# Adaln attention with a mixture of experts: results of the experts added by the scatters into two rows per token

## The chip, the cores and the metric

The kernel runs on one core of a Trainium2 chip. The metric is the device time of one execution in microseconds (us). Four engines compute: TensorE (PE in the profile, PEld for its weight loads), VectorE (DVE), ScalarE (ACT) and GpSimd (POOL). SyncE (SP) only issues transfers; GpSimd issues the indirect ones. Each engine works through its own queue in order, and engines wait for each other with semaphores.

## The reference, cut to what matters

x has 1024 tokens of 256 numbers. One attention layer with modulated layer norm comes first, then a mixture of 32 experts, of which each token uses 4:

```python
h = _layernorm(x) * (1 + ca) + sa
x = x + ga * attention(h)                      # causal, one head of 256
h = _layernorm(x) * (1 + cb) + sb
scores = sigmoid(h @ gate_w.T); sc = scores + gate_bias
# 4 groups of 8 experts: the 2 groups with the largest sum of their two best, then the 4 best experts in them
topk_w = scores[topk_idx] / (sum + 1e-20)
buf[flat_e, slot] = h[token]                   # 64 slots per expert
ob = (silu(buf @ w1) * (buf @ w3)) @ w2        # per expert
y = ob[flat_e, slot]                           # 0 where a token found no slot
out = (y.reshape(n, K, H) * topk_w * 2.0).sum(1) + shared(h)
x = x + gb * out
```

## The kernel before, in words

The whole kernel is one program with every engine's order of work written out by hand, in one block per engine. The 1024 tokens are NT = 8 tiles of 128. Up to about 80 us the tiles go through attention and the second layer norm. From about 60 us the routing runs in three batches of tiles (`BATCHES`), mostly on VectorE: `route_scores`, `route_choose`, `route_names` (L937, the names of the four chosen experts as numbers), `route_hot` (a one-hot of token, expert and rank), `route_mask`, `place_products` and `place_slots` (the slot of each token in its expert). ScalarE's `hot_values` (L613) multiplies the one-hot with the token's number and with its rank, and TensorE's `map_slots` (L1488) turns that into two tables over the slots: which token lies in a slot, and with which rank. VectorE's `slot_index` (L992) makes the indices for gather and scatter from them. Meanwhile TensorE computes the shared expert, in parts between the routing products.

The 32 experts have 64 slots each. Two experts make one transfer r (`PAIRS` = 16, 128 slots); two transfers make one group g (`EGROUPS` = 8). GpSimd's queue holds all indirect transfers: `gather` (L462) reads the token rows (288 numbers: 256 and 32 scores) from the DRAM table `token_rows` for transfer r; `give_back` (L470) scatters the results of transfer r to the DRAM table `results`. It issues the gathers of groups 0 to 6, then scatters 0 and 1, gathers 14 and 15, and then the other scatters. An empty slot's index points beyond the table and that row isn't moved. The scatter of r waits for `ob_done` > r, VectorE's evacuation of that transfer.

TensorE works group by group: `turn_slots` (transposes the gathered rows; waits for the gathers), `expert_up`, `turn_hid`, `expert_down`. ScalarE and VectorE evacuate between them; VectorE's `expert_evac` (L1116) scales the result and puts it into one of four buffers `ob`. The buffer of group g is used again by group g + 4, once the scatters of group g have landed (semaphores `returned`).

`results` has 4 rows per token, one for each rank, cleared early by one 4 MB transfer (L373). Only transfers 0 to 12 (`BACK` = 13) go through it. The last three come back by one-hot products: VectorE builds the matrices `back` and `back_first`, and TensorE's `return_first` and `return_last` multiply them with the result buffers. When all scatters have landed, SP loads the 8 tiles of `results` (512 KB each, the first and the last in halves; L398 to L403), VectorE (`add_ranks`, `add_rank`) adds the four ranks of tiles 0 to 3 and 6 and one rank of 7, TensorE (`add_ranks`, L1620) adds the ranks of 4, 5 and the rest of 7 with products by the identity, VectorE adds everything to `base`, and SP stores the tiles.

Lines that answer to this in the profile: L465 gathers, L474 scatters, L1123 evacuation of results, L400, L402 and L403 loads of results, L351 stores, L944 names, L951 one-hot, L913 and L935 MAX8, L620 rank values, L1497 slot tables, L1542 `turn_slots`, L1615 `return_last`, L1187 additions to `base`, L448 and L450 GpSimd's additions early in the kernel.

Of the kernel before, what the change touches and what calls it, by code (L numbers as in the profile page):

```python
# [19 lines left out]
P = 128  # L20
# [10 lines left out]
TOPK = 4  # L31
# [8 lines left out]
def adaln_attention_moe(nc, x, qkv, o_proj, gamma, beta, gate_w, gate_bias, w1, w2, w3,  # L40
# [14 lines left out]
    BACK = PAIRS - 3  # L55
# [7 lines left out]
    results_d = nc.dram_tensor("results", (N * TOPK, H), F32).ap()  # L63
    rows_tiles = rows_d[0:N].rearrange("(i p) h -> p i h", p=P)
    results_rows = results_d.rearrange("(i p k) h -> p i (k h)", p=P, k=TOPK)

    with ExitStack() as ctx:
# [89 lines left out]
        back_first = w13_sb[:, 16:18].rearrange("p e w k f -> p (e w k f)").rearrange("p (t q) -> p t q", t=NT)  # L157
        yin = [w13_sb[:, 2 * i:2 * i + 2].rearrange("p e w k f -> p (e w k f)") for i in range(NT)]
# [34 lines left out]
        names = sb("names", [P, TB, TOPK], F16)  # L193
# [19 lines left out]
        y_rest_loaded = {i: sem(f"y_rest_loaded{i}") for i in (0, NT - 1)}  # L213
        out_stored = sem("out_stored")
        returned = [sem(f"returned{b}") for b in range(4)]
# [72 lines left out]
        back_first_done = sem("back_first_done")  # L288
# [28 lines left out]
        SUM_ORDER = [0, 1, 2, 3, 6, 4, 5, 7]  # L317
        STORE_ORDER = [0, 1, 2, 3, 4, 6, 5, 7]
        ON_DVE = (0, 1, 2, 3, 6)
# [5 lines left out]
        newt2 = sb("newt2", [P, NT])  # L325
# [23 lines left out]
        def store(sp, n, i):  # L349
            sp.wait_ge(final_done, n + 1)  # L350
            sp.dma_start(out_d[:, i, :], base[:, i, :]).then_inc(out_stored, 16)  # L351

        @block.sync
        def _(sp):
# [16 lines left out]
            z = prob[:, :, :].rearrange("p b n -> p (b n)")  # L371
            sp.dma_start(rows_d[N:N + 1, :], z[0:1, 0:ROW]).then_inc(rows_stored, 16)
            sp.dma_start(results_d.rearrange("(p a) c -> p (a c)", p=P).rearrange("p (b n) -> p b n", n=N),  # L373
                         z[:, 0:N].unsqueeze(1).to_broadcast([P, 8, N])).then_inc(results_zeroed, 16)
# [3 lines left out]
            w = E // 4  # L378
            for g in range(4):
                e = slice(w * g, w * g + w)  # L380
                if g == 3:
                    sp.wait_ge(mod_mm, 3)
                    sp.wait_ge(wvo_mm, 1)
                    sp.wait_ge(qT_mm, 2)
                for what, w_d in enumerate((w1, w3)):
                    sp.dma_start(w13_sb[:, e, what], w_d[e].rearrange("e (p k) f -> p e (k f)", k=KT)
                                 .rearrange("p e (k f) -> p e k f", k=KT)).then_inc(experts_loaded[g], 16)
                sp.dma_start(w2_sb[:, e], w2[e].rearrange("e p n -> p e n")).then_inc(experts_loaded[g], 16)
# [7 lines left out]
            for b in range(4):  # L396
                sp.wait_ge(returned[b], 16 * sum(r // 2 % 4 == b for r in range(BACK)))
            for i in range(NT):  # L398
                if 0 < i < NT - 1:
                    sp.dma_start(yin[i], results_rows[:, i, :]).then_inc(y_loaded[i], 16)  # L400
                else:
                    sp.dma_start(yin[i][:, 0:2 * H], results_rows[:, i, 0:2 * H]).then_inc(y_loaded[i], 16)  # L402
                    sp.dma_start(yin[i][:, 2 * H:], results_rows[:, i, 2 * H:]).then_inc(y_rest_loaded[i], 16)  # L403
            for n, i in enumerate(STORE_ORDER):
                store(sp, n, i)
# [3 lines left out]
        def _(pool):  # L409
# [24 lines left out]
            g.iota(iota_i[:, 0:E], [[1, E]], base=1, channel_multiplier=0).then_inc(consts, 1)  # L434
            g.iota(iota_i[:, 32:32 + P], [[1, P]], base=0, channel_multiplier=0).then_inc(consts, 1)
            g.iota(iota_i[:, 160:160 + NT], [[P, NT]], base=-N, channel_multiplier=1).then_inc(consts, 1)
            pool.wait_ge(consts, 12)
            g.tensor_copy(enum[:, :, :], iota_i[:, 0:E].unsqueeze(2).to_broadcast([P, E, TOPK])).then_inc(consts, 1)
            g.tensor_copy(count_f[:, :], iota_i[:, 32:32 + P]).then_inc(consts, 1)
            g.tensor_copy(token_no[:, :], iota_i[:, 160:160 + NT]).then_inc(consts, 1)  # L440

# [20 lines left out]
            def gather(g):  # L462

                for r in (2 * g, 2 * g + 1):
                    nc.gpsimd.indirect_dma_start(  # L465
                        out=slot_in[:, r, :], out_offset=None, in_=rows_d,
                        in_offset=bass.IndirectOffsetOnAxis(ap=gather_idx[:, r:r + 1], axis=0),
                        bounds_check=N, oob_is_err=False).then_inc(gathered[g], 16)

            def give_back(g):  # L470

                for r in range(2 * g, min(2 * g + 2, BACK)):
                    pool.wait_ge(ob_done, r + 1)
                    nc.gpsimd.indirect_dma_start(  # L474
                        out=results_d, out_offset=bass.IndirectOffsetOnAxis(ap=res_idx[:, r:r + 1], axis=0),
                        in_=ob[g % 4][:, (r % 2) * H:(r % 2 + 1) * H], in_offset=None,
                        bounds_check=N * TOPK - 1, oob_is_err=False).then_inc(returned[g % 4], 16)

            AHEAD = 6
            for g in range(EGROUPS):  # L480
                gather(g)
                if g == AHEAD:
                    pool.wait_ge(results_zeroed, 16)
                    pool.wait_ge(ridx_done, 1)
                if g >= AHEAD:
                    give_back(g - AHEAD)
            for g in range(EGROUPS - AHEAD, (BACK + 1) // 2):
                give_back(g)

        @block.scalar  # L490
        def _(act):
# [200 lines left out]
            act.wait_ge(consts, 16)  # L692
# [40 lines left out]
        def _(dve):  # L733
# [203 lines left out]
            def route_names(b):  # L937
# [6 lines left out]
                step(v.tensor_scalar(names[:, 0:n, :], idx8[:, 0:n, 0:TOPK], 1.0, None, ALU.add))  # L944

            def route_hot(b):
# [5 lines left out]
                                names[:, 0:n, :].unsqueeze(2).to_broadcast(shape), ALU.is_equal).then_inc(hot_done, 1)  # L952
# [11 lines left out]
            def score_sums():  # L964

                dve.wait_ge(mask_done, len(BATCHES))
                chain(v.tensor_tensor(picked, mask_bf[:, :, :], score, ALU.mult))
# [13 lines left out]
            def place_slots(b):  # L981
# [3 lines left out]
                dve.wait_ge(consts, 16)  # L985
# [6 lines left out]
            def slot_index():  # L992
# [10 lines left out]
                v.scalar_tensor_tensor(out=res_idx[:, :], in0=slot_token[:, :], scalar=float(TOPK),  # L1003
                                       in1=slot_rank[:, :], op0=ALU.mult, op1=ALU.add).then_inc(ridx_done, 1)
# [37 lines left out]
            dve.wait_ge(consts, 15)  # L1042
# [57 lines left out]
            def scores_of_slots(g):  # L1100

                for side in range(2):
                    half = slice(CAP * side, CAP * side + CAP)
                    step(v.tensor_copy(slot_score[half, 2 * g:2 * g + 2],
                                       slot_flat[half, (2 * g) * (ROW + 2) + H + side::ROW + 2][:, 0:2]))
# [21 lines left out]
            def back_map(i):  # L1127

                for r in range(2):
                    last = v.tensor_scalar(back[:, r, i, :], count_f[:, :], float(P * i),  # L1130
                                           slot_token[:, BACK + 1 + r:BACK + 2 + r], ALU.add, ALU.is_equal)
                last.then_inc(back_done, 1)

            def back_map_first(i):

                v.tensor_scalar(back_first[:, i, :], count_f[:, :], float(P * i),
                                slot_token[:, BACK:BACK + 1], ALU.add, ALU.is_equal).then_inc(back_first_done, 1)

            slot_evac(0)
            shared_add(1)  # L1140
            for g in range(EGROUPS - 1):
# [11 lines left out]
                elif g >= 5:  # L1153
                    for i in range(4 * g - 20, 4 * g - 16):
                        back_map_first(i)
            scores_of_slots(EGROUPS - 1)
            expert_evac(EGROUPS - 2)
            expert_hid(EGROUPS - 1)
# [5 lines left out]
            def add_rank(i, k):  # L1164

                dve.wait_ge(y_loaded[i], 16)
                chain(v.scalar_tensor_tensor(out=base[:, i, :], in0=yin[i][:, H * k:H * k + H], scalar=scale2[:, i:i + 1],
                                             in1=base[:, i, :], op0=ALU.mult, op1=ALU.add))

            def add_ranks(i):  # L1170

                if i == 0:
                    add_rank(i, 0)
                    add_rank(i, 1)
                    dve.wait_ge(y_rest_loaded[i], 16)
                    chain(v.tensor_tensor(yin[i][:, 0:H], yin[i][:, 2 * H:3 * H], yin[i][:, 3 * H:4 * H], ALU.add))
                else:
                    dve.wait_ge(y_loaded[i], 16)
                    chain(v.tensor_tensor(yin[i][:, 0:2 * H], yin[i][:, 0:2 * H], yin[i][:, 2 * H:4 * H], ALU.add))
                    chain(v.tensor_tensor(yin[i][:, 0:H], yin[i][:, 0:H], yin[i][:, H:2 * H], ALU.add))  # L1180
# [3 lines left out]
            def add_sums(i):  # L1184

                dve.wait_ge(sum_mm, SUM_ORDER.index(i) + 1)
                last = v.scalar_tensor_tensor(out=base[:, i, :], in0=SUM_BANK[i][:, 0:H], scalar=scale2[:, i:i + 1],  # L1187
# [490 lines left out]
```

## Time and profile before

| what | us |
|---|---|
| median of 3 runs (lowest to highest) | 156.09 (155.84 to 157.12) |
| the profiled execution, its own time | 156.59 |
| span of that execution in the trace | 154.8 |
| TensorE busy | 145.5 |
| VectorE busy | 109.9 |
| ScalarE busy | 64.6 |
| GpSimd busy | 47.4 |

The profile shows one execution. Times in its rows count from the start of its span. "Idle before <- releaser" is the time that an engine stood still before an instruction, and what ended it. TensorE's granted clock is 0.9 or more of full speed in all forty slices of the span.

### The profile page before, as it was taken

How to read it: one execution, taken by the hardware profiler on the slowest of the kernel's cores; microseconds unless marked ns; L12 is line 12 of the kernel's file. 1: busy time of each engine (PE TensorE's matmuls, PEld its weight loads, DVE VectorE, ACT ScalarE, POOL GpSimd, SP SyncE). 2: the span in 40 equal slices, each digit the busy share in tenths (PEclk: the TensorE clock that was granted, in tenths of full speed). 3: DMA queues.
4: the chain of work that ended last, by engine and by line, in shares of the span. 5: the costliest groups of instructions: out<-in, count | busy, mean ns of one | idle time of the engine just before them, and what ended most of it. 6: DMA issues, size and time to landing. Idle time of an engine off the chain costs nothing.

```text
span 154.8 us, 2665 instructions
## 1 busy us (share of the span) xinstructions
PE 145.5 (94%) x865; PEld 105.3 (68%) x865; DVE 109.9 (71%) x388; ACT 64.6 (42%) x171; POOL 47.4 (31%) x68
## 2 busy tenths in 40 slices
PE   0999999999999999999999999999999999999892
PEld 0966566856655676579787888875566665588671
DVE  2529899788788558869965895344788878356984
ACT  3154684169413542774986993012333442100000
POOL 8400001519922000000000001777777776500000
PEclk9999999999999999999999999999999999999999
DMA  4999999999999999300200300344452312148993
GB/s 103 317 386 307 421 422 392 354 348 348 349 348 347 350 348 351 135 0 4 76 0 0 114 4 2 82 111 116 110 127 70 89 44 81 58 156 316 413 358 118
DMA packets 21904, 31.27 MB, mean 202 GB/s; under 512 B 2017, under 2 KB 17927, under 8 KB 21890
## 3 DMA queue, kind: packets, MB, share of 16 engines
q1 hardware_dynamic: 20498, 27.71, 52.1%
q0 software_dynamic: 1392, 3.39, 8.6%
q8 instruction: 7, 0.11, 0.3%
q14 instruction: 7, 0.06, 0.1%
HBM read 23.65 MB, written 8.13 MB: 205 GB/s over the span
## 4 chain that ended last, share of the span: by engine, by line
PE 65%; DMA 14%; DVE 6%; SPq 5%; ACT 4%; issue 3%; POOL 1%; DVEq 0%; POOLq 0%
PE bank L1221 10%; PE bank L1558 9%; PE score_pair L1221 8%; DMA w_sb<-in_L_wmod_dram 7%; PE bank L1364 6%; DMA w_sb<-results 6%; PE score_pair L1416 6%; PE score_pair L1342 4%; PE score_pair L1338 4%; PE bank L1416 4%; PE bank L1580 3%; PE score_pair L1542 2%; PE bank L1351 2%; SPq L400 2%; DMA results<-arena,res_idx 2%
## 5 line engine op out<-in xcount | busy, mean ns | idle before, releaser
L465 POOL DMA_INDIRECT arena<-token_rows,gather_idx x16 | 16.3, 1018 | 49.9 <-DVE gather_idx L997 45.3
L1558 PE MATMUL bank<-w_sb,arena 128*64 128x256 f32 x128 | 17.0, 387 | 0.0
L1364 PE MATMUL bank<-arena 128*128 128x256 f32 x56 | 13.8, 383 | 0.4 <-issue 0.4
L448 POOL TENSOR_TENSOR base<-aT,mod 128x256 f32<-128x256 f32 x8 | 5.9, 732 | 25.3 <-DVE aT L810 20.5
L474 POOL DMA_INDIRECT results<-arena,res_idx x11 | 11.1, 1006 | 4.0 <-issue 2.1
L1558 PEld LDWEIGHTS bank<-w_sb,arena 128*64 128x64 f32 x128 | 8.3, 136 | 5.2 <-issue 2.0
L1364 PEld LDWEIGHTS bank<-arena 128*128 128x128 f32 x56 | 10.0, 190 | 2.5 <-issue 1.5
L560 ACT ACTIVATE prob<-score_pair,nmax 128x128 f32<-128x128 f32 (+7 forms) x8 | 5.9, 740 | 12.6 <-DVE nmax L881 12.6
L1338 PE MATMUL score_pair<-arena 128*128 128x512 f32 (+3 forms) x24 | 9.9, 493 | 0.3 <-issue 0.3
L1342 PE MATMUL score_pair<-arena 128*128 128x512 f32 (+3 forms) x24 | 10.1, 504 | 0.0
L596 ACT ACTIVATE h2T<-bank,modc 128x128 f32<-128x128 f32 x16 | 6.5, 454 | 5.9 <-PE bank L1372 5.9
L1233 PE MATMUL score_pair<-ones_bf,ident_bf 128*128 128x128 bf16 x46 | 5.1, 313 | 3.9 <-POOL ident_bf L420 3.9
L1580 PE MATMUL bank<-w_sb,prob 128*64 128x256 f32 x64 | 8.3, 381 | 0.0
L709 ACT ACTIVATE arena<-score_pair,modc 128x256 f32<-128x256 f32 x8 | 4.5, 563 | 9.1 <-PE score_pair L1542 8.7
L716 ACT COPY prob<-score_pair 128x256 f32<-128x256 f32 x8 | 3.0, 372 | 12.5 <-PE score_pair L1571 12.5
L1221 PE MATMUL bank<-arena 128*128 128x256 f32 x32 | 7.5, 382 | 0.0
L1233 PEld LDWEIGHTS score_pair<-ones_bf,ident_bf 128*128 128x128 bf16 x46 | 4.8, 149 | 3.9 <-POOL ident_bf L420 3.9
L880 DVE TENSOR_REDUCE bmax<-score_pair 128x1 f32<-128x128 f32 (+7 forms) x8 | 6.0, 748 | 2.0 <-PE score_pair L1342 2.0
L512 ACT ACTIVATE lnv<-mv,eps 128x1 f32<-128x1 f32 (+1 forms) x9 | 2.6, 290 | 11.4 <-DVE mv L765 10.8
L1221 PE MATMUL score_pair<-arena,w_sb 128*128 128x512 f32 x16 | 7.2, 596 | 0.0
L1112 DVE TENSOR_TENSOR h2T<-h2T,bank 128x256 f32<-128x256 f32 x8 | 3.4, 421 | 4.6 <-ACT h2T L728 4.6
L1221 PEld LDWEIGHTS bank<-arena 128*128 128x128 f32 x32 | 5.8, 190 | 0.7
(210 smaller groups left out, 337.7 us busy)
## 6 DMA issues: line engine op xcount, KB each, us to landing
w_sb<-in_L_ffn_w_dram SPq DMA_DIRECT2D x12, 1024.0 KB, 12.3
results<-prob SPq DMA_DIRECT2D x1, 4096.0 KB, 16.3
w_sb<-results SPq DMA_DIRECT2D x6, 512.0 KB, 8.0
token_rows<-rows SPq DMA_DIRECT2D x8, 144.0 KB
xin<-in_L_attn_x_dram SPq DMA_DIRECT2D x4, 256.0 KB, 5.2
w_sb<-in_L_wmod_dram SPq DMA_DIRECT2D x1, 1024.0 KB, 10.2
w_sb<-results SPq DMA_DIRECT2D x4, 256.0 KB, 6.1
out_dram<-base SPq DMA_DIRECT2D x8, 128.0 KB, 2.7
```

The source lines that it names most:

```text
L465: nc.gpsimd.indirect_dma_start(out=slot_in[:, r, :], out_offset=None, in_=rows_d, in_offset=bass.IndirectOffsetOnAxis(ap=gather_idx[:, r:r ...
L474: nc.gpsimd.indirect_dma_start(out=results_d, out_offset=bass.IndirectOffsetOnAxis(ap=res_idx[:, r:r + 1], axis=0), in_=ob[g % 4][:, (r % ...
L596: last = a.activation(h2T[:, k, P * i:P * i + P], ring_bank(f"x{i}")[:, P * k:P * k + P], ACT.Identity, bias=modc[:, 1, k:k + 1], scale=mo ...
L880: chain(v.tensor_reduce(bmax[:, i:i + 1], score_pair[i % 2][:, 0:n], AX_X, ALU.max))
L1221: last = t.matmul(dst, lhsT, rhs, start=(n == 0), stop=(n == len(terms) - 1))
L1233: t.matmul(bank[1][:, 0:P], ident_bf[:, :], ones_bf[:, :], start=True, stop=True)
L1338: t.matmul(dst[:, 0:w], qT[:, 0, P * i:P * i + P], xnT[:, 0, 512 * b:512 * b + w], start=True, stop=False)
L1342: last = t.matmul(dst[:, 0:w], qT[:, 1, P * i:P * i + P], xnT[:, 1, 512 * b:512 * b + w], start=False, stop=True)
L1364: last = t.matmul(PV_BANK[i][:, 0:H], probT[:, i % 2, j, :], vo[:, j, :], start=(j == 0), stop=(j == i))
L1416: last = t.matmul(SH_BANK[key][:, 256 * c:256 * c + 256], w[:, k, P * ft:P * ft + P], h2T[:, k, 512 * half + 256 * c:512 * half + 256 * c ...
L1558: last = t.matmul(bank[4 + g % 2][CAP * side:CAP * side + CAP, 2 * F * r:2 * F * r + 2 * F], slotT[:, k, CAP * e:CAP * e + CAP], w13_sb[:, ...
L1580: last = t.matmul(bank[6 + g % 2][CAP * side:CAP * side + CAP, H * r:H * r + H], hidT[:, g % 2, r, CAP * side:CAP * side + CAP], w2_sb[:, ...
```

## The change

The table `results` gets 2 rows per token in place of 4, and 256 spare rows. The scatters add to what lies there. So that one scatter never holds two results for one row, the experts are put in another order: position 4i + g holds expert i of routing group g, and the loads of the weights follow it, in transfers of 4 experts (24 in place of 12, the same bytes). The names of a token's four experts are sorted by position, so that its ranks alternate between the two rows; an empty slot goes to a spare row. Since an add must not meet another one on the same row, scatters 1 to 4 wait until the scatter before has landed, and later ones until the one before the last has. GpSimd issues 12 gathers, and then the last four gathers one by one behind scatters 0 to 3. Transfers 0 to 13 go through the table, 14 and 15 come back by one-hot products (`back_first` and its products are gone). SP loads 8 tiles of 256 KB; GpSimd adds the two halves of tiles 0 to 5, TensorE those of 6 and 7. In the last group TensorE does both upward products before `expert_down` of group 6, and VectorE does `expert_hid` of group 7 before the evacuation of group 6.

```diff
-    BACK = PAIRS - 3
+    BACK = PAIRS - 2
+    HALVES = 2
...
-    results_d = nc.dram_tensor("results", (N * TOPK, H), F32).ap()
+    results_d = nc.dram_tensor("results", (N * HALVES + 2 * P, H), F32).ap()
...
-            for b in range(4):
-                sp.wait_ge(returned[b], 16 * sum(r // 2 % 4 == b for r in range(BACK)))
+            sp.wait_ge(returned[BACK - 2], 16)
+            sp.wait_ge(returned[BACK - 1], 16)
             for i in range(NT):
...
+                sp.dma_start(yin[i], results_rows[:, i, :]).then_inc(y_loaded[i], 16)
...
+            def give_back(r):
+
+                pool.wait_ge(ob_done, r + 1)
+                if 1 <= r <= 4:
+                    pool.wait_ge(returned[r - 1], 16)
+                elif r > 4:
+                    pool.wait_ge(returned[r - 2], 16)
+                nc.gpsimd.indirect_dma_start(
+                    out=results_d, out_offset=bass.IndirectOffsetOnAxis(ap=res_idx[:, r:r + 1], axis=0),
+                    in_=ob[r // 2 % 4][:, (r % 2) * H:(r % 2 + 1) * H], in_offset=None,
+                    bounds_check=N * HALVES + 2 * P - 1, oob_is_err=True, compute_op=ALU.add)\
+                  .then_inc(returned[r], 16)
+
+            AHEAD = 12
+            for r in range(AHEAD):
+                gather(r)
+            pool.wait_ge(results_zeroed, 16)
+            pool.wait_ge(ridx_done, 1)
+            for r in range(BACK):
+                give_back(r)
+                if AHEAD + r < PAIRS:
+                    gather(AHEAD + r)
+
+            for i in range(NT - len(ON_PE)):
+                pool.wait_ge(y_loaded[i], 16)
+                g.tensor_tensor(yin[i][:, 0:H], yin[i][:, 0:H], yin[i][:, H:2 * H], ALU.add).then_inc(y_summed, 1)
...
-                for k in range(TOPK):
-                    last = a.activation(hot_val[:, 1, first:first + n, :, k], hot[:, first:first + n, :, k], ACT.Copy,
-                                        scale=float(k))
+                for half in range(HALVES):
+                    last = a.activation(hot_val[:, 1, first:first + n, :, half::HALVES],
+                                        hot[:, first:first + n, :, half::HALVES], ACT.Copy, scale=float(half))
...
-                step(v.tensor_scalar(names[:, 0:n, :], idx8[:, 0:n, 0:TOPK], 1.0, None, ALU.add))
+                e = idx8[:, 0:n, 0:TOPK]
+                chain(v.tensor_scalar(key_part[:, 0:n, :], e, EG - 1, None, ALU.bitwise_and))
+                chain(v.scalar_tensor_tensor(out=keys[:, 0:n, 0:TOPK], in0=key_part[:, 0:n, :], scalar=float(E - 1),
+                                             in1=e, op0=ALU.mult, op1=ALU.add))
+                for t in range(n):
+                    step(v.max(names[:, t, :], keys[:, t, :]))
...
-                v.scalar_tensor_tensor(out=res_idx[:, :], in0=slot_token[:, :], scalar=float(TOPK),
-                                       in1=slot_rank[:, :], op0=ALU.mult, op1=ALU.add).then_inc(ridx_done, 1)
+                step(v.scalar_tensor_tensor(out=junk, in0=slot_token[:, :], scalar=float(N),
+                                            in1=junk_no, op0=ALU.is_ge, op1=ALU.mult))
+                chain(v.scalar_tensor_tensor(out=slot_row, in0=slot_token[:, :], scalar=float(HALVES),
+                                             in1=slot_rank[:, :], op0=ALU.mult, op1=ALU.add))
+                v.tensor_tensor(res_idx[:, :], slot_row, junk, ALU.add).then_inc(ridx_done, 1)
...
                 dve.wait_ge(down_mm, g + 1)
                 if g >= 4:
-                    dve.wait_ge(returned[g % 4], 16 * 2 * (g // 4))
+                    dve.wait_ge(returned[2 * g - 8], 16)
+                    dve.wait_ge(returned[2 * g - 7], 16)
...
             scores_of_slots(EGROUPS - 1)
+            expert_hid(EGROUPS - 1)
             expert_evac(EGROUPS - 2)
-            expert_hid(EGROUPS - 1)
             expert_evac(EGROUPS - 1)
...
+            add_sums(0)
+            add_sums(1)
             for i in range(4):
...
+                add_halves(i)
+                add_sums(i + 2)
+            add_halves(4)
+            add_halves(5)
             add_sums(6)
...
             expert_up(last_g, 0)
+            expert_up(last_g, 1)
             expert_down(last_g - 1)
-            expert_up(last_g, 1)
+            turn_hid(last_g)
             shared_down(3, (0,))
-            turn_hid(last_g)
+            expert_down(last_g)
             shared_down(3, (1,))
-            expert_down(last_g)
```

## Rows read from the trace of the kernel before

**Rows 1.** The page: busy time of the engines (us, share of span), GpSimd's DMA queue (packets, MB).

```profile
PE 145.5 (94%) x865; PEld 105.3 (68%) x865; DVE 109.9 (71%) x388; ACT 64.6 (42%) x171; POOL 47.4 (31%) x68
...
q0 software_dynamic: 1392, 3.39, 8.6%
```

**Rows 2.** Chain of waits near its end: start us, us, what.

```profile
132.24 0.98 POOL results L474
...
133.53 2.42 DMA results<-arena,res_idx
...
136.08 0.32 SPq L402
```

**Rows 3.** VectorE in order of time, last batch's routing: start, us, engine, line, operation.

```profile
86.94 0.91 DVE L913 MAX8 g_top<-r_sc 128x8 f32<-128x8 f32 x12
...
90.32 0.17 DVE L944 TENSOR_SCALAR names<-idx 128x12 f16<-128x12 uint32 x1
90.52 0.36 DVE L951 TENSOR_TENSOR hot<-enum,names 128x384 f16<-128x384 f16 x1
...
93.27 0.56 DVE L989 TENSOR_TENSOR xin<-xin,pk 128x768 f16<-128x768 f16 x1
```

**Rows 4.** VectorE's idle time (in brackets, with releaser) behind the first two batches.

```profile
66.86 1.23 DVE L880 TENSOR_REDUCE bmax<-score_pair 128x1 f32<-128x1024 f32 x1 [0.90 <-PE score_pair L1342]
...
79.94 0.48 DVE L889 SCALAR_TENSOR_TENSOR base<-score_pair,rinv,base 128x256 f32<-128x256 f32 x1 [1.01 <-PE score_pair L1364]
```

**Rows 5.** ScalarE in order of time: the first exp, and the last batch's rank values.

```profile
29.77 0.37 ACT L560 ACTIVATE prob<-score_pair,nmax 128x128 f32<-128x128 f32 x1 [4.42 <-DVE nmax L881]
...
91.81 1.05 ACT L620 ACTIVATE mod<-hot 128x96 f16<-128x96 f16 x4
```

**Rows 6.** DMA issues: the clearing of the results (KB, us to landing).

```profile
results<-prob SPq DMA_DIRECT2D x1, 4096.0 KB, 16.3
```

**Rows 7.** GpSimd's queue in order of time.

```profile
96.00 1.24 POOL L465 DMA_INDIRECT arena<-token_rows,gather_idx  x1 [45.30 <-DVE gather_idx L997]
...
130.88 1.06 POOL L474 DMA_INDIRECT results<-arena,res_idx  x1 [0.95 <-DVE arena L1123]
...
133.53 0.98 POOL L474 DMA_INDIRECT results<-arena,res_idx  x1 [0.30 <-issue]
```

**Rows 8.** GpSimd's sequencer (POOLq), windows 94 to 96.5 and 130 to 130.5 us: durations, starts.

```profile
L465 POOLq MOVE  x3: 29/29/29, 95.1 to 96.3; - x3
...
L474 POOLq MOVE  x1: 29/29/29, 130.1 to 130.1; - x1
```

**Rows 9.** From issue to landing, of the gathers (L465), then of the scatters (L474).

```profile
DMA to landing us min/median/max: 2.9/3.3/4.5
...
DMA to landing us min/median/max: 2.1/2.4/3.1
```

**Rows 10.** GB/s in 40 slices of 0.05 us: 97 to 99 us (first gather), 134 to 136 us (last scatter).

```profile
GB/s 0 0 0 0 0 0 0 0 0 0 0 0 0 0 0 0 0 0 276 369 184 184 369 184 369 0 369 369 185 92 0 0 0 0 0 0 0 0 0 0
...
GB/s 328 246 82 0 0 0 0 0 0 0 0 0 0 0 0 0 0 0 0 0 0 410 328 410 164 573 328 246 164 0 0 0 0 0 0 0 0 0 0 0
```

**Rows 11.** In order of time: first evacuation, turn_slots(7), one tile of return_last.

```profile
111.86 0.88 DVE L1123 SCALAR_TENSOR_TENSOR arena<-bank,slot_score,mod 128x256 f32<-128x256 f32 x2
...
126.72 0.60 PE L1542 MATMUL score_pair<-ident,arena 128*128 128x128 f32 x4
...
140.06 1.03 PE L1615 MATMUL bank<-aT,xin 128*128 128x256 f32 x4
```

**Rows 12.** DMA: issues in 136 to 138 us; SP's queue in 136.9 to 144.1 us (packets, MB).

```profile
w_sb<-results SPq DMA_DIRECT2D x2, 256.0 KB, 2.9
...
q1 hardware_dynamic: 733, 2.17, 84.6%
```

**Rows 13.** GpSimd's early additions (ns min/median/max); VectorE's last addition.

```profile
L450 POOL TENSOR_TENSOR base<-base,xin x8: 721/724/735, 27.3 to 42.5; 128x256 f32<-128x256 f32 x8
...
152.13 0.48 DVE L1187 SCALAR_TENSOR_TENSOR base<-score_pair,scale,base 128x256 f32<-128x256 f32 x1
```

More of the change, by code:

```diff
@@ L394, in _ @@
                     sp.dma_start(rows_tiles[:, i, :], rows[:, i, :]).then_inc(rows_stored, 16)
-            for b in range(4):
-                sp.wait_ge(returned[b], 16 * sum(r // 2 % 4 == b for r in range(BACK)))
+            sp.wait_ge(returned[BACK - 2], 16)
+            sp.wait_ge(returned[BACK - 1], 16)
             for i in range(NT):
[L399 to L405, printed above, removed]
+                sp.dma_start(yin[i], results_rows[:, i, :]).then_inc(y_loaded[i], 16)
+            for i in range(NT):
+                store(sp, i)
             sp.wait_ge(out_stored, 16 * NT)
@@ L460, in _ @@
             pool.wait_ge(gidx_done, 1)
[L462 to L488, printed above, removed]
+            def gather(r):
+                nc.gpsimd.indirect_dma_start(
+                    out=slot_in[:, r, :], out_offset=None, in_=rows_d,
+                    in_offset=bass.IndirectOffsetOnAxis(ap=gather_idx[:, r:r + 1], axis=0),
+                    bounds_check=N, oob_is_err=False).then_inc(gathered[r // 2], 16)
@@ L691, in _ @@
             gate_exp(2)
-            act.wait_ge(consts, 16)
+            act.wait_ge(consts, 19)
             hot_values(0)
@@ L1162, in _, with add_sums @@
             dve.wait_ge(scale_done, 1)
[L1164 to L1176, printed above, removed]
-                else:
-                    dve.wait_ge(y_loaded[i], 16)
-                    chain(v.tensor_tensor(yin[i][:, 0:2 * H], yin[i][:, 0:2 * H], yin[i][:, 2 * H:4 * H], ALU.add))
-                    chain(v.tensor_tensor(yin[i][:, 0:H], yin[i][:, 0:H], yin[i][:, H:2 * H], ALU.add))
+            def add_sums(i):
+                dve.wait_ge(sum_mm, i + 1)
+                last = v.scalar_tensor_tensor(out=base[:, i, :], in0=SUM_BANK[i][:, 0:H], scalar=scale2[:, i:i + 1],
+                                              in1=base[:, i, :], op0=ALU.mult, op1=ALU.add)
+                if i in ON_PE:
+                    last.then_inc(final_done, 1)
+                else:
+                    step(last)
@@ L1614, in return_last, with add_halves @@
                 for r in range(2):
-                    last = t.matmul(SUM_BANK[i][:, 0:H], back[:, r, i, :], ob[3][:, H * r:H * r + H], start=False,
-                                    stop=(i in ON_DVE and r == 1))
-                if i in ON_DVE:
+                    last = t.matmul(SUM_BANK[i][:, 0:H], back[:, r, i, :], ob[3][:, H * r:H * r + H], start=(r == 0),
+                                    stop=(i not in ON_PE and r == 1))
+                if i not in ON_PE:
                     last.then_inc(sum_mm, 1)
-            def add_ranks(i, first=0):
+            def add_halves(i):
@@ L1622, in add_ranks @@
                 pe.wait_ge(y_loaded[i], 16)
-                for k in range(first, TOPK):
-                    if i == NT - 1 and k == 2:
-                        pe.wait_ge(y_rest_loaded[i], 16)
+                for k in range(HALVES):
                     last = t.matmul(SUM_BANK[i][:, 0:H], ident[:, :], yin[i][:, H * k:H * k + H], start=False,
-                                    stop=(k == TOPK - 1))
+                                    stop=(k == HALVES - 1))
                 last.then_inc(sum_mm, 1)
-            pe.wait_ge(back_first_done, NT)
```

115 lines of the change are left out of this document (45 added, 70 removed).

## Prediction, made before the result was known

> **What bounds the kernel now.** I read the page first (busy shares, queues), then the chain of waits from its end backwards, then GpSimd's instructions in order of time, then the transfers. The page shows no engine full: TensorE is busy nearly all the time, GpSimd 31% [rows 1]. But a mean over stages says little here. The chain shows what each stage hangs on: TensorE's products up to about 128 us, then the last scatter on GpSimd's queue: issued at 133.53 us, landed 2.42 us later, at 135.95 us (call this moment T), and only then does SP begin to load the results [rows 2]. From T to the end of the span are 154.8 - 135.95 = 18.85 us, in which 4 MB of results come back, are added and stored. So the change touches two stretches of the path: the queue of gathers and scatters that fixes T, and the tail behind T. A third, the routing, is touched lightly.
>
> **Routing.** The names of the chosen experts were one VectorE instruction (0.17 us); now they are two chained ones and a MAX8 for each tile. The nearest rows give 0.17 us and about 0.03 us between chained ones, and 0.91/12 = 0.08 us for a MAX8 [rows 3]: 2 x 0.2 + 3 x 0.08 - 0.2 = 0.45 us for three tiles. In the first two batches VectorE stands idle for 0.90 and 1.01 us soon after, waiting for TensorE [rows 4], which takes the 0.45 in. In the last batch nothing does: slot placing ends at 93.27 + 0.56 = 93.83 us and TensorE's map_slots starts at once, so everything behind it comes 0.45 us later. ScalarE's rank values go from four instructions to two of double width; they end at 91.81 + 1.05 = 92.86 us, a microsecond before the slots are placed [rows 3, 5], so that gains nothing. The scatter indices take two more small VectorE instructions; they are first needed by the first scatter, at some 113 us, and by turn_slots(0), which needs the gathers anyway. Cost nothing.
>
> **Loads and clearing.** Expert loads are the same bytes in twice as many transfers; clearing shrinks from 4 to 2.25 MB. The clearing was in before ScalarE needed it: its first exp was released by VectorE, not by that DMA [rows 5, 6]. Both cost and gain nothing; the extra constants lie in GpSimd's idle start.
>
> **The scatters: where T comes from.** Before, GpSimd issues 16 gathers and 13 scatters back to back; each takes 1.0 us and the next starts 0.30 us later, so 1.3 us a piece (29 x 1.3 = 37.7 us of the 38.5 from 96.0 to 134.5) [rows 7, 8]. Nothing waits for a scatter to land except a buffer four groups later. Now scatters 1 to 4 each wait for the landing of the one before, and scatter r from 5 on for that of r - 2. Behind each waiting scatter on GpSimd's queue stand the later scatters and, behind scatters 0 to 3, gathers 12 to 15.
>
> What a landing wait costs has two parts. First, what happens after the wait: in back-to-back work the sequencer has the next DMA ready and only 0.30 us pass, but where it truly waited, its MOVE ran at 130.1 us and the DMA began at 130.88; for the first gather 95.1 and 96.0 [rows 7, 8]. That is 0.75 to 0.9 us; with 0.1 us from landing to sequencer (SP needs 135.95 to 136.08 [rows 2]) I take 0.85. Second, the time L from the start of a scatter that adds to its landing. The trace has none. Plain scatters: 2.1 to 3.1, median 2.4 us [rows 9]; nothing makes an add shorter, so 2.1 is the lower end. The upper end is a gather (3.3) and a scatter (2.4) one after the other with one issue of 1.0: 4.7 us. Between: the plain scatters moved only part of their rows (queue 0 moved 3.39 MB; 16 gathers of 147 KB leave 1.03 MB, 79 of 131 KB per scatter [rows 1]); now unused slots go to spare rows, all in bounds. The last scatter's packets lie in about 0.40 us, a full gather's in 0.60 [rows 10]: +0.2. The old contents must be read too, the same bytes once more: about +0.5. L = 2.4 + 0.2 + 0.5 = 3.1 us, near the gather's 3.3, which also reads DRAM by row.
>
> The Trainium skill, "Collectives: The Full Stack", section Part 3, says that a reduction in the DMA is slower not for the add but because it reads two sources through one ring. No run here shows it yet; it would be this same doubling of the data phase.
>
> Sum: gather 11 frees GpSimd early enough; the first result buffer is ready at 111.86 + 0.45 (first of the two instructions) = 112.3 [rows 11], with the routing shift 112.8, plus 0.8: scatter 0 starts at 113.6. Scatters 0 to 4 then follow at L + 0.85 = 3.95 us, and from there two scatters per 3.95 us, so scatter 12 starts at 113.6 + 8 x 3.95 = 145.2 and scatter 13 at 146.5. T = 146.5 + 3.1 = 149.6, 13.65 us later than before. In general T = 121.7 + 9L: every 0.1 us on L is 0.9 us.
>
> Who else waits: gather 15 starts 1.3 us behind scatter 3, at 126.8, and lands 3.3 later at 130.1; turn_slots(7) stood at 126.72, now 127.2 [rows 11], so TensorE stands for about 2.9 us. That and the new order of the last group (both upward products and the last hid before the evacuation of group 6) put the last result buffer at some 140 us. TensorE's last products, eight tiles of about 1 us [rows 11], end near 148, before T plus a load. So they stay hidden, as do the dropped first products and rank sums.
>
> **The tail.** Before: 18.85 us. Now eight loads of 256 KB. The first transfers of that size landed 2.9 us after their issue, so the first is in at T + 3.0; the trace moved 2.17 MB from 136.9 to 144.1 us [rows 12], so the last is in at T + 0.95 + 7.2 = T + 8.2. GpSimd adds six halves at 0.72 us each [rows 13], about the loads' pace; each starts some 0.8 us after its load as above. The last, with loads every 0.75 us, ends at T + 8.2; VectorE's three remaining additions (0.48 us each, and their waits) bring T + 9.8, the store and end 154.8 - 152.6 = 2.2 us more [rows 13]: T + 12.0. The tail shrinks by 6.85 us.
>
> **Sum.** End = 149.6 + 12.0 = 161.6 us, 6.8 over the span of 154.8. The profiled execution took 156.59 us, so 163.4 against its own time; the median of the runs shown is 0.5 lower, which makes 162.9 us. By L: the span changes by 9L - 21.1 us, even only at L = 2.34.
>
> **Rivals.** (a) The second read overlaps the first and only the rows count: L = 2.6, end 157.1, time 158.4. For it: the packets are only 0.40 of a scatter's 2.4 us, the rest is fixed. Against: the gather, which differs by a read from DRAM, takes 0.9 us more. The Trainium skill, "DMA: Bandwidth & Descriptors", section Anatomy of one DMA, says that a GpSimd DMA costs a fixed 2 us, mostly completion, plus bytes at the fabric's rate; the trace's 2.4 agrees, and by it a second read would hardly count, which is this rival.
> (b) The read from DRAM comes ahead of everything: the gather's extra 0.9 less the 0.2 of its rows goes on top of 3.1: L = 3.8, T = 155.9, end 167.9, time 169.2. For it: the new value can't be written before the old is there. Against: reads of other rows can be under way.
> (c) Faster: an add as cheap as a plain scatter (2.4) and a wait that costs the queue 0.35 us, as in back-to-back work, since the sequencer can prepare behind other work. Then scatter 0 starts at 112.85, the step is 2.75, T = 112.85 + 22 + 1.3 + 2.4 = 138.55, end 150.55, time 151.8. It decides when L plus the restart stays under about 3.2 us. Against: both restarts seen took 0.75 or more, and half the rows went unmoved in the 2.4.
>
> **Chances.** Forecast (L from 2.8 to 3.5) 0.45; (a) 0.19; (b) 0.18; (c) 0.18. The runs shown spread over 0.8%, so about 1% (1.6 us) is what can be told. Case (a) lies at +1.5%, so I count 0.12 of it within 1% and the rest slower: faster 0.18, same 0.12, slower 0.70. The range reaches from near (c), 152.5, to a little past (b), 170.0; the forecast's own is 160 to 167.
>
> **What would show it.** Right: scatters on GpSimd starting about 4 us apart for the first five, landing medians near 3.1, idle time before them released by the scatter's own DMA, gathers 12 to 15 spread out, turn_slots(7) waiting about 3 us, the last landing near 149 us and 12 us behind it. Wrong: landings of 2.6 or less; restarts of 0.3 us; scatters waiting for VectorE rather than for landings; a tail that doesn't shrink.

## The result, and the profile after

The changed kernel took 173.55 us (median of 10 runs, 172.44 to 174.84), the one before 156.17 us in the same jobs: ratio 1.1105, 95% interval 1.1063 to 1.1147. Slower was forecast, but at 162.9 us and with a range up to 170.0, so the size was wrong. The profiled execution took 173.55 us with a span of 171.7.

The page of the changed kernel: span, busy times, TensorE's granted clock in 40 slices (tenths), GpSimd's DMA queue.

```profile
span 171.7 us, 2627 instructions
...
PE 142.7 (83%) x835; PEld 101.5 (59%) x835; DVE 106.4 (62%) x382; ACT 64.0 (37%) x165; POOL 61.2 (36%) x78
...
PEclk9999999999999999999999999999997599995558
...
q0 software_dynamic: 2784, 4.20, 15.5%
```

Beside [rows 1]: TensorE and VectorE do less than before, GpSimd more, and the span is 16.9 us longer, so for TensorE and VectorE the added time is waiting. The clock, which stood at nine tenths or more throughout, falls in the slices from 129 to 137 us and again at the end. GpSimd's queue moved 4.20 MB; less 16 gathers of 147 KB, that is 131 KB for each of 14 scatters: all rows, as forecast.

GpSimd's queue in order of time, after (gathers are L467, scatters L479):

```profile
113.99 1.65 POOL L479 DMA_INDIRECT results<-arena,res_idx  x1 [1.67 <-DVE arena L1143]
115.94 1.06 POOL L467 DMA_INDIRECT arena<-token_rows,gather_idx  x1 [0.31 <-issue]
118.74 1.59 POOL L479 DMA_INDIRECT results<-arena,res_idx  x1 [1.75 <-DMA results<-arena,res_idx]
...
132.63 1.59 POOL L479 DMA_INDIRECT results<-arena,res_idx  x1 [1.72 <-DMA results<-arena,res_idx]
134.52 1.56 POOL L479 DMA_INDIRECT results<-arena,res_idx  x1 [0.30 <-issue]
137.25 1.55 POOL L479 DMA_INDIRECT results<-aT,res_idx  x1 [1.16 <-DMA results<-arena,res_idx]
...
151.10 1.55 POOL L479 DMA_INDIRECT results<-arena,res_idx  x1 [0.81 <-DMA results<-arena,res_idx]
153.22 1.55 POOL L479 DMA_INDIRECT results<-arena,res_idx  x1 [0.57 <-issue]
```

Scatters 0 to 4 start at 113.99 to 132.63 us, 4.66 us apart; then two scatters take about 4.6 us. Compare [rows 7]: before, an issue took 0.98 us, now 1.55 and more. The idle time is released by the scatters' own DMA, as forecast. Two waiting rows, at 127.96 and 141.80 us, name VectorE instead; but the results that they send had been ready since about 117.0 and 127.7 us, and the scatter that each had to await landed 0.85 us before the start.

From issue to landing, of the changed kernel's scatters; and GB/s in 40 slices of 0.1 us from 153.2 us, the last scatter being the second hump:

```profile
DMA to landing us min/median/max: 3.7/3.8/4.2
...
GB/s 102 61 61 113 133 102 154 184 164 123 72 31 10 0 0 0 0 0 0 0 0 82 72 61 51 41 61 164 143 184 195 113 82 41 21 0 0 0 0 0
```

Landing takes 3.8 us where plain scatters took 2.4 [rows 9]. The last one's data lie in 14 slices, 1.4 us, where the last plain one needed 0.40 [rows 10].

The chain of waits of the changed kernel, in order of time:

```profile
113.99 3.90 DMA results<-arena,res_idx
117.89 0.02 issue
...
118.74 3.81 DMA results<-arena,res_idx
...
129.86 3.11 DMA arena<-token_rows,gather_idx
...
133.01 1.12 PE score_pair L1538 x4
...
153.22 3.91 DMA results<-arena,res_idx
...
157.19 0.32 SPq L403
...
159.92 5.57 DMA w_sb<-results
...
165.54 2.07 PE bank L1616 x4
167.61 1.40 PE score_pair L1616 x4
```

From a landing (117.89) to the next start (118.74) pass 0.85 us. The last scatter lands at 157.13 us, against 135.95 before [rows 2]: 21.2 us later. From there to the end are 14.6 us, against 18.85: 4.3 us won. 21.2 - 4.3 = 16.9 us, the whole difference. Gather 15, queued behind scatter 3, holds TensorE until 133.01:

```profile
133.01 1.12 PE L1538 MATMUL score_pair<-ident,arena 128*128 128x128 f32 x4 [4.94 <-DMA arena<-token_rows,gather_idx]
```

The profile's chain runs through this wait, because it puts scatter 8 (141.80) down to VectorE, as said above. What scatter 8 waited for was the landing of scatter 6, at 140.95.

### The profile page after: what moved, and what is told of

Read it like the earlier page. It is cut to its first block, busy times and chain, and to the rows that moved or that the text cites. A ratio compares the mean times of both kernels' runs of the same rounds, so it can differ in the third digit from the quotient of the medians.

```text
span 171.7 us, 2627 instructions
## 1 busy us (share of the span) xinstructions
PE 142.7 (83%) x835; PEld 101.5 (59%) x835; DVE 106.4 (62%) x382; ACT 64.0 (37%) x165; POOL 61.2 (36%) x78
## 3 DMA queue, kind: packets, MB, share of 16 engines
q0 software_dynamic: 2784, 4.20, 15.5%
## 4 chain that ended last, share of the span: by engine, by line
PE 51%; DMA 22%; DVE 8%; issue 7%; ACT 4%; POOL 3%; SPq 3%; POOLq 0%; DVEq 0%
DMA results<-arena,res_idx 11%; PE bank L1217 9%; PE score_pair L1217 7%; DMA w_sb<-in_L_wmod_dram 6%; PE bank L1360 6%; PE bank L1554 5%; PE score_pair L1338 4%; PE score_pair L1334 4%; POOL results L479 3%; DMA w_sb<-results 3%; PE bank L1412 3%; PE score_pair L1412 3%; PE bank L1347 2%; DMA arena<-token_rows,gather_idx 2%; PE bank L1576 2%
## 5 line engine op out<-in xcount | busy, mean ns | idle before, releaser
L467 POOL DMA_INDIRECT arena<-token_rows,gather_idx x16 | 16.5, 1032 | 50.4 <-DVE gather_idx L1013 45.8
L479 POOL DMA_INDIRECT results<-arena,res_idx x12 | 18.9, 1573 | 13.6 <-DMA results<-arena,res_idx 7.2
L1360 PE MATMUL bank<-arena 128*128 128x256 f32 x56 | 13.8, 383 | 0.4 <-issue 0.4
L1616 PE MATMUL bank<-w_sb,ident 128*128 128x256 f32 x4 | 2.1, 674 | 14.1 <-DMA w_sb<-results 14.1
L1190 DVE SCALAR_TENSOR_TENSOR base<-w_sb,scale,base 128x256 f32<-128x256 f32 x6 | 4.3, 726 | 14.5 <-POOL w_sb L497 14.2
L1360 PEld LDWEIGHTS bank<-arena 128*128 128x128 f32 x56 | 10.0, 190 | 2.5 <-issue 1.5
L1338 PE MATMUL score_pair<-arena 128*128 128x512 f32 (+3 forms) x24 | 10.1, 504 | 0.0
L1616 PEld LDWEIGHTS bank<-w_sb,ident 128*128 128x128 f32 x4 | 1.2, 323 | 14.7 <-DMA w_sb<-results 14.5
L1538 PE MATMUL score_pair<-ident,arena 128*128 128x128 f32 x32 | 5.4, 296 | 5.2 <-DMA arena<-token_rows,gather_idx 5.2
L1116 DVE TENSOR_SCALAR arena<-score_pair,modc 128x256 f32<-128x256 f32 x8 | 4.3, 535 | 8.8 <-PE score_pair L1538 8.8
L1576 PE MATMUL bank<-w_sb,prob 128*64 128x256 f32 x64 | 9.2, 412 | 0.0
L1538 PEld LDWEIGHTS score_pair<-ident,arena 128*128 128x128 f32 x32 | 3.9, 150 | 6.2 <-DMA arena<-token_rows,gather_idx 5.7
```

Source lines behind the costliest of these rows:

```text
L467: nc.gpsimd.indirect_dma_start(out=slot_in[:, r, :], out_offset=None, in_=rows_d, in_offset=bass.IndirectOffsetOnAxis(ap=gather_idx[:, r:r ...
L479: nc.gpsimd.indirect_dma_start(out=results_d, out_offset=bass.IndirectOffsetOnAxis(ap=res_idx[:, r:r + 1], axis=0), in_=ob[r // 2 % 4][:, ...
L1338: last = t.matmul(dst[:, 0:w], qT[:, 1, P * i:P * i + P], xnT[:, 1, 512 * b:512 * b + w], start=False, stop=True)
L1360: last = t.matmul(PV_BANK[i][:, 0:H], probT[:, i % 2, j, :], vo[:, j, :], start=(j == 0), stop=(j == i))
L1538: last = t.transpose(bank[k][:, P * r:P * r + P], slot_in[:, 2 * g + r, P * k:P * k + P], ident[:, :])
L1576: last = t.matmul(bank[6 + g % 2][CAP * side:CAP * side + CAP, H * r:H * r + H], hidT[:, g % 2, r, CAP * side:CAP * side + CAP], w2_sb[:, ...
```

## Experiments

All ran beside the kernel before on the same chip. Six start from the changed kernel, three from the one before.

**The add taken out, waits kept**

```diff
-                    bounds_check=N * HALVES + 2 * P - 1, oob_is_err=True, compute_op=ALU.add)\
+                    bounds_check=N * HALVES + 2 * P - 1, oob_is_err=True)\
```

> The changed kernel with plain scatters in place of adding ones (the add is left out, so a token's later results overwrite its earlier ones in the two rows); all landing waits and all rows stay. Theory A, the landing waits set the end and each costs the landing time L plus 0.85 us: with a plain scatter of all rows, L about 2.6 us, the steps shrink from 4.65 to 3.45 us, the last landing comes near 145.5 us in place of 157.1, and the time falls by 11 to 12 us to about 162 us, still above the kernel before. Rival B, only the dearer issue on GpSimd counts (1.55 us for an adding scatter, 1.0 for a plain one): 14 x 0.55 = 7.7 us less, about 166 us. Rival D, the add itself costs nothing that the waits don't cost anyway: less than 2 us.

Measured: 161.94 us (160.42 to 162.34), ratio to before 1.0379 (1.0315 to 1.0444). That is 11.6 us less than the changed kernel, the amount of theory A; the dearer issue alone would have left 166. Its queue on the page, its scatters' landings, GB/s in 40 slices of 0.05 us from 143.4 us (the last scatter), and GpSimd near the end:

```profile
q0 software_dynamic: 1440, 4.20, 9.3%
...
DMA to landing us min/median/max: 2.4/2.5/4.0
...
GB/s 0 0 0 0 0 0 0 0 0 0 0 573 410 246 573 328 328 82 82 0 0 0 0 0 0 0 0 0 0 0 0 0 0 0 0 0 0 0 0 0
...
136.30 0.98 POOL L479 DMA_INDIRECT results<-arena,res_idx  x1 [0.96 <-DVE aT L1143]
137.62 0.98 POOL L479 DMA_INDIRECT results<-arena,res_idx  x1 [0.34 <-issue]
141.10 0.99 POOL L479 DMA_INDIRECT results<-arena,res_idx  x1 [2.50 <-DMA results<-arena,res_idx]
```

All rows of a plain scatter land in 2.5 us, against 2.4 with some 60% of them: the rows cost 0.1, not 0.2. The last one's data lie in 8 slices, 0.40 us, so what the 1.4 us of the changed kernel have more is the add's and not the rows'. The bytes of the queue are the same with the add and without, 4.20 MB, but the packets are 2784 in place of 1440: 96 more for each of the 14 scatters. One landing took 4.0 us (136.30), and the scatter that waited for it began 1.5 us late.

**Two back for all scatters**

```diff
-                if 1 <= r <= 4:
-                    pool.wait_ge(returned[r - 1], 16)
-                elif r > 4:
+                if r >= 2:
                     pool.wait_ge(returned[r - 2], 16)
```

> The changed kernel with one rule for all scatters: scatter r waits for the landing of r - 2, also for r up to 4 (scatter 1 waits for none). Same instructions, same rows, adds stay. Theory A: the first five scatters are set by GpSimd's own work rather than by landings; scatter 4 starts near 127 us in place of 132.6, gather 15 lands near 129 in place of 133, and the end comes 5 to 6 us earlier, time about 168 us. Rival B (issue alone): the same instructions, so no change, within 1 us.

Measured: 167.62 us (167.14 to 168.03), 5.9 us less than the changed kernel, as theory A had it. No instruction was taken away, so a price of the issue alone can't explain it. GpSimd of this run: scatters 4, 5 and 6.

```profile
126.56 1.59 POOL L477 DMA_INDIRECT results<-arena,res_idx  x1 [0.30 <-issue]
128.45 1.56 POOL L477 DMA_INDIRECT results<-arena,res_idx  x1 [0.31 <-issue]
131.24 1.55 POOL L477 DMA_INDIRECT results<-aT,res_idx  x1 [1.22 <-DMA results<-arena,res_idx]
```

Scatter 4 starts at 126.56 in place of 132.63, and the first idle time that a landing ends comes with scatter 6.

By the numbering of the experts this rule is also enough to keep two adds off one row. A token's four experts come from at most two routing groups, and its results for one row are two apart in the sorted order. By 4i + g they then lie at least four positions apart, so two transfers. So the wait for the scatter just before, which cost the 5.9 us, is not needed for that.

**The kernel before with adds, no landing waits**

```diff
-                        bounds_check=N * TOPK - 1, oob_is_err=False).then_inc(returned[g % 4], 16)
+                        bounds_check=N * TOPK - 1, oob_is_err=False, compute_op=ALU.add).then_inc(returned[g % 4], 16)
```

> The kernel before with adding scatters into its cleared table of four rows per token (each row gets one add); no landing waits, unused slots still dropped. Theory A: this shows the price of the add without the waits: issue 1.55 us in place of 1.0 for 13 scatters, 7.2 us more on a queue that had about 0.7 us of idle time, and a landing about 1 us longer: last landing near 143.5 us, time about 163.5 us. Rival, the add's issue hides beside the experts: under 2 us.

Measured: 165.93 us (165.17 to 166.18), ratio 1.0651 (1.0609 to 1.0693): 10.2 us for the add alone, 2.4 more than expected. GpSimd's last scatters and TensorE's last products of this run:

```profile
137.70 1.56 POOL L474 DMA_INDIRECT results<-arena,res_idx  x1 [0.30 <-issue]
139.57 1.56 POOL L474 DMA_INDIRECT results<-arena,res_idx  x1 [0.30 <-issue]
...
153.41 6.64 PE L1626 MATMUL bank<-w_sb,ident 128*128 128x256 f32 x16 [7.39 <-DMA w_sb<-results]
159.89 1.46 PE L1626 MATMUL score_pair<-w_sb,ident 128*128 128x256 f32 x6
```

The queue runs back to back at 1.87 us a scatter, and the last lands at 139.57 + 3.7 = 143.3 us, as expected. The rest is in the tail: TensorE waits 7.39 us, and its 16 products then take 6.64 us; before, the same 16 took 3.72 behind a wait of 0.51:

```profile
146.78 3.72 PE L1626 MATMUL bank<-w_sb,ident 128*128 128x256 f32 x16 [0.51 <-DMA w_sb<-results]
```

In windows of 2 us the granted clock of the run with adds was 0.50 from 150 to 158 us.

**The kernel before with the waits of the change, plain scatters**

```diff
                     pool.wait_ge(ob_done, r + 1)
+                    if 1 <= r <= 4:
+                        pool.wait_ge(returned[r - 1], 16)
+                    elif r > 4:
+                        pool.wait_ge(returned[r - 2], 16)
```

(with one semaphore for each scatter in place of one for each buffer)

> The kernel before with the landing waits of the change (scatter r waits for r - 1 up to r = 4, then for r - 2); scatters stay plain, rows dropped, L about 2.4 us. Theory A: step 2.4 + 0.85 = 3.25 us, scatter 4 at about 128, scatter 12 at about 141, last landing near 143.5 in place of 135.95, time about 163.5 us. Rival, plain scatters land before their successor could start anyway (1.3 us a piece, two back): under 2 us.

Measured: 167.3 us (166.15 to 168.37), ratio 1.0744 (1.0675 to 1.0814): 11.6 us for the waits alone, 3.8 more than expected. Its scatters 9 to 11:

```profile
136.65 0.98 POOL L478 DMA_INDIRECT results<-arena,res_idx  x1 [0.53 <-issue]
138.26 0.98 POOL L478 DMA_INDIRECT results<-arena,res_idx  x1 [0.62 <-issue]
141.61 0.98 POOL L478 DMA_INDIRECT results<-arena,res_idx  x1 [2.37 <-DMA results<-arena,res_idx]
```

Scatter 9 took 4.1 us to land and scatter 2 took 3.4, where the median is 2.4; each goes straight into the chain. The last landing is at 145.3 us, 1.8 later than worked out, and the tail behind it 20.3 us in place of 18.85, with TensorE's clock again down to about half in it.

**Unused rows dropped**

```diff
-                    bounds_check=N * HALVES + 2 * P - 1, oob_is_err=True, compute_op=ALU.add)\
+                    bounds_check=N * HALVES - 1, oob_is_err=False, compute_op=ALU.add)\
```

> The changed kernel with the spare rows out of bounds, so that an unused slot's row isn't moved, as in the kernel before (the tokens' results stay the same); adds and landing waits stay. If the rows make the long data phase (1.4 us for the last adding scatter, 0.40 for the last plain one): with about 60% of the rows L falls by 0.5 us from 3.85, the last landing by 9 x 0.5 = 4.5 us, time about 169 us. If it is the add and the fixed parts alone: within 1 us of 173.5.

Measured: 171.55 us (171.03 to 172.62), 2.0 us less, between the two expectations. The median landing fell from 3.8 to 3.7 us only, though single ones to 2.9. The spare rows are a small part.

**TensorE kept busy before its last products**

```diff
             return_last(NT - 1)
+            pe.wait_ge(warm_ok, 1)
+            pe.wait_ge(returned[BACK - 1], 16)
+            for _ in range(120):
+                t.matmul(bank[1][:, 256:256 + P], ident_bf[:, :], ones_bf[:, :], start=True, stop=True)
             add_halves(6)
```

(`warm_ok` is given by VectorE's first addition from that bank)

> The changed kernel with 120 small matmuls on TensorE from the last landing on, into a part of PSUM that nobody reads, so that TensorE doesn't stand idle before its last products. If the tail is longer than forecast because TensorE's clock had fallen (0.5 to 0.6 in slices of the tail; its last eight products took 3.5 us): the tail shrinks by about 2 us, time about 171.5 us. If the loads of the results set the tail: no change, within 0.5 us.

Measured: 172.54 us (172.05 to 173.75), 1.0 us less. TensorE's small matmuls and its products of tiles 6 and 7 in this run, and the windows of the changed kernel (L1616 there) and of this one; columns of a window are us, busy time of PE, PEld, DVE, ACT, POOL, then TensorE's granted clock, DMA share, GB/s:

```profile
156.56 8.84 PE L1634 MATMUL score_pair<-ones_bf,ident_bf 128*128 128x128 bf16 x120 [5.68 <-DMA results<-arena,res_idx]
165.24 1.08 PE L1620 MATMUL bank<-w_sb,ident 128*128 128x256 f32 x4
166.16 1.03 PE L1620 MATMUL score_pair<-w_sb,ident 128*128 128x256 f32 x4
...
164.00:166.00 2.00, 2.00 (x30) 1.92 (x27) 1.90 (x4) 0.00 (x0) 0.63 (x1) 1.00 0.74 254
```

```profile
165.54 2.07 PE L1616 MATMUL bank<-w_sb,ident 128*128 128x256 f32 x4 [14.08 <-DMA w_sb<-results]
167.40 1.59 PE L1616 MATMUL score_pair<-w_sb,ident 128*128 128x256 f32 x4
...
164.00:166.00 2.00, 0.46 (x1) 0.46 (x2) 1.90 (x4) 0.00 (x0) 1.51 (x2) 0.50 1.02 361
```

The first fence is this run, the second the changed kernel. After 14.08 us of waiting the clock is at 0.50, its lower level of 1.2 GHz, and the eight products take 3.5 us; with the clock at 1.00 they take 1.95. So the clock cost 1.5 us of the tail.

In the traces the tail is 13.7 us in place of 14.6, so 0.9 came back. The medians alone would not show it, since the intervals of the two ratios to the kernel before overlap (1.1028 to 1.1122 here, 1.1063 to 1.1147 for the changed kernel). The edit itself stood in the way of the rest: tile 6 was in at about 164.2 us (issued at 159.2, 5.0 us to landing), but the 120 small matmuls kept TensorE busy for another microsecond.

**No add, two back**

The first two edits together; the add is left out here as well.

> The changed kernel with plain scatters (the add is left out, as in the first experiment) and the two-back rule for all scatters. Theory A: L 2.5 us, so the first five scatters are paced by GpSimd's own work (2.6 us for a scatter and a gather), scatter 4 at about 123.5, then 3.35 us a pair, last landing near 141, the tail about 14 us: end near 155, time about 157 us, up to 1.5 more if one landing comes late (4 us) as in two runs with waits. So without the add the rest of the change would be about even with the kernel before. Rival: the two-back rule gains nothing once L is short: 162 us, as in the first experiment.

Measured: 159.36 us (158.45 to 159.83), ratio 1.0192 (1.0139 to 1.0245): 2.6 us less than with the waits of the change, and still 3 us above the kernel before. One landing took 4.2 us again. The last landing came at 142.6 us. Scatter 0 started at 113.64, and 17 more pieces back to back at 1.32 us, with 2.4 to land, would have ended near 138.5 (an estimate from this run's rows). So even without the add the landing waits cost some 4 us, about what the tail gives back (14.6 us in place of 18.85).

**Two back, dropped rows and busy TensorE**

> The changed kernel with the three edits together that each gave something: two-back rule, unused rows dropped, small matmuls on TensorE while it waits for the results. If they add up: 173.55 - 6 - 2 - 1, about 164.5 us. If they overlap (dropped rows gain where landings set the pace, and the two-back rule has taken part of that): 165.5 to 167 us. In no theory does it reach the kernel before.

Measured: 164.59 us (164.15 to 165.08), ratio 1.0539 (1.0495 to 1.0583). The three gains add up (9.0 us of 8.9). It is the best version of the change that computes the whole result, and it doesn't reach the kernel before.

**The kernel before with the two-back rule alone**

> The kernel before with the two-back rule alone, plain scatters. Theory A: 2.4 + 0.85 = 3.25 us a pair from scatter 2 (119.8) on, scatter 12 at about 136, last landing near 138.5 in place of 135.95: time about 158.5 us, and up to 1.5 more with one late landing. So of the 11 us that all waits cost there, most lie in the one-back rule of the first five. Rival, each landing wait costs the same wherever it stands: about 165 us.

Measured: 161.48 us, from 159.04 to 162.48 over five runs; ratio 1.0374 (1.0327 to 1.042). In the profiled execution, the quickest, the last landing is at 137.8 us (expected 138.5) and the time 159.04. The median lies 3 us above the expectation; TensorE's mean granted clock was 1.00 in the quickest and 0.98 to 0.99 in the others; whether late landings make those longer was not seen, as they have no trace. Against the run with the change's waits it is 5.8 us less by the medians and 8.3 by the two profiled executions: the one-back rule of the first five is half of the waits' 11.6 us or more.

## Why the prediction was right in direction and wrong in size

**Routing, loads, clearing: right.** The first gather came at 96.68 us in place of 96.00, 0.7 where 0.45 had been worked out (over the runs it came at 95.52 to 96.00 in the kernel before and at 95.81 to 96.68 in the changed one, so 0.25 is within the spread).

**The queue of landing waits: right as a mechanism.** The restart after a landing was 0.85 us, the value taken. The formula T = 121.7 + 9L gives 121.7 + 9 x 3.8 = 155.9 with the measured L, and T was 157.1. Scatters 0 to 4 were one step apart, later ones two to a step; gathers 12 to 15 spread out, and TensorE waited 4.94 us at turn_slots(7) (2.9 forecast), hidden: the results of scatter 8 had been ready long before, and TensorE's last products before the loads ended at 151.5 us, ahead of T.

**The step that failed is the term L, "L = 2.4 + 0.2 + 0.5 = 3.1 us".** It was 3.8. Two of its parts were wrong. The issue of an adding scatter takes 1.55 us where 1.0 was kept: 0.55 that the sum doesn't have. And the data phase takes 1.4 us, not 0.40 + 0.2 + 0.5 = 1.1. Rows cost half of the 0.2 at most, so the add put about 1.0 us on the data phase where 0.5 had been set for reading the old contents. Why it is so much stays open; what the trace shows beside it is the packets, 144 for a scatter in place of 48 for the same bytes.

The path holds nine landings, so 0.7 us became 6.3 of the 7.5 us by which T was missed. Scatter 0 came 0.4 us late, and scatter 13 2.1 us behind scatter 12 in place of 1.3: the longer issue makes 1.85 of that, and the rest is the wait for scatter 11, which had itself waited for a landing of 4.2 us (scatter 9).

Rival (b) had named 3.8 us for another reason, a read from DRAM ahead of everything; that the trace shows the issue and the data phase longer speaks against that reason, though a part of it isn't ruled out. Its 3.8 was right by luck, and its end of 167.9 us still lay 3.8 below the span of 171.7. Rival (a), by the Trainium skill's page "DMA: Bandwidth & Descriptors", section Anatomy of one DMA, had the second read hardly count; the measurement, 3.8 us for the same bytes written, decides against it. The doubled data phase that the Trainium skill's page "Collectives: The Full Stack", section Part 3, would make falls short of it: 0.40 became 1.4 us with the same rows. Rival (c) fell at both conditions: L and the restart.

**The tail: half right.** It shrank by 4.3 us, 6.85 had been forecast. The loads came nearly as worked out: TensorE's wait for tile 6 ended at 165.54, 8.4 us behind the last landing, and the last tile was in 9.0 behind it (8.2 had been worked out for the last). What was missed is what follows: TensorE's products of tiles 6 and 7 stand on the path, 1.95 us at full clock, where the sum had charged them nothing, and 1.5 more because the clock had fallen in the wait. Together 3.5 us from there to VectorE's last addition. The tail was 14.6 us in place of the 12.0 worked out; its 2.6 and the 7.5 of T make the 10.1 us by which the forecast end, 161.6, missed the span of 171.7.

**What the change would be worth without its scatters' price.** In the kernel before, the add alone costs 10.2 us and the waits alone 11.6. That 10.2 + 11.6 less the tail's 4.3 comes to 17.5, where 17.4 was measured, is partly luck. The two edits moved the last landing by 7.3 and 9.35 us, 16.7 together, and the whole change by 21.2: in a chain the longer landing is paid at every link, and there is one scatter more. The rest of the two prices is mostly their tails, longer by 1.9 and 1.4 us. With neither the add nor the one-back rule the change is still 3 us behind the kernel before.

## What to carry to other kernels

A transfer that nobody waits for costs its issue; the same transfer with the next one waiting for its landing costs issue, data, completion and restart, here 4.7 us in place of 1.87 for an adding scatter and 3.3 in place of 1.3 for a plain one, and every tenth counts as often as there are links in the chain. So before adding such a chain, count the links, measure the landing of exactly that transfer by itself (the kernel before with the add and nothing else would have shown it), and set the wait as far back as the conflict allows. An engine that waits long for the last data should not have the last products on its list unless its clock is counted at the lower level.

## What the runs showed of the hardware that I had not expected

- An adding scatter from GpSimd holds the engine 1.55 us, a plain one 0.98, for the same 128 rows of 1 KB; and the time hardly depends on how many rows are dropped (landing 3.7 against 3.8 us).
- Single landings are late: 4.0 to 4.2 us with a median of 2.4 or 2.5, at scatter 10 of the run without add, scatter 9 of the run with plain scatters and waits, scatter 3 of the run without add and two back. Where nobody waits they cost nothing; in a chain each costs about its excess. What makes them late stays open, and no run was made for it. The traces name a suspect: in each of the three, one of the seven packets of the queue that the page calls "instruction" (q8) began 1.3 to 2.0 us into that very scatter. It took 0.9 to 1.4 us of one of the 16 DMA engines (its share of 16, below, in a window of 1 us from 137, 138 and 123 us). The highest landing of the changed kernel, 4.2 us, holds one too (145.3 us), and so does the 4.6 us of scatter 2 in the run with two back for all scatters (122.2 us). That is a coincidence in time and not a shown cause: in the run with the two-back rule alone such a packet (137.3 us) met the last scatter, which landed in 2.4.

```profile
q8 instruction: 1, 0.02, 8.6%
...
q8 instruction: 1, 0.02, 7.7%
...
q8 instruction: 1, 0.02, 5.5%
```

- TensorE's granted clock was 0.50, its lower level, behind waits of 7.4 and 14.1 us in the tails of two runs, and 1.00 again under the run of small matmuls.
